# A graph layer on one core: where the first edge gathers read, where they land, and how many may wait

### Which function is being tuned?

```python
xn = _layernorm(x, axis=-1)
# _L0_gnn_ref(xn, ...)
W = jnp.einsum('rb,bio->rio', comp, basis)
h_all = jnp.einsum('ni,rio->nro', node_feats, W)
msgs = h_all[src, edge_types]
agg = jax.ops.segment_sum(msgs, dst, num_segments=node_feats.shape[0])
...
x = x + _L0_gnn_ref(xn, src, dst, ...) + _L0_mix_ref(xn[None], ...)[0]
x = x + _L0_ffn_ref(_layernorm(x, axis=-1)[None], ...)[0]
```

### Which lines change?

The first 24 gathers (octets 0 to 2) read x itself, as soon as the source indices are in SBUF. They are put between the building of constants on GpSimd. VectorE takes the statistics of the rows where they landed, and ScalarE normalises them in place. The gathers of octets 0 to 23 land in a ring of 32 places inside the half of `acc` that is needed late; from octet 24 on they use `gath` as before. ScalarE, no longer GpSimd, clears `acc`, tile by tile beside the octets, and VectorE makes the constants' first fills. The test for the fallback path moves to octet 3. In the tail, the 53-row tile is gathered and stored as 64 rows, the store with indices past the bound for the rows that do not exist.

```diff
+HIGH = 16
+STAGE = KD * B * 4
+EARLY = 24
+RAW = 3
+NEAR, MIDDLE = 8, 33
+CLEAR = {0: 2, NEAR: HIGH, MIDDLE: NT}
+SPRAY = 16
+EDGE_ROWS = -(-LAST // SPRAY) * SPRAY
...
+def moved(t):
+    return P if t < NT - 1 else EDGE_ROWS
...
+        def place_of(n):
+            if n >= EARLY * OCT:
+                return gath[:, n % OCT, :]
+            c, i = divmod(n % STAGE, 4)
+            at = c * NPAD + HIGH * P + i * D
+            return acc_raw[:, at:at + D]
...
+            def gather(n):
+                table = x if n < RAW * OCT else xn_d
+                if n < EARLY * OCT:
+                    if n >= STAGE:
+                        pool.wait_ge(multiplied, n - STAGE + 1 + OCT)
+                    done = landed[n % STAGE // PAIR]
+                else:
+                    pool.wait_ge(multiplied, n + 1 if n >= (EARLY + 1) * OCT else n - STAGE + 1 + OCT)
+                    done = gathered[n % OCT]
+                g.indirect_dma_start(place_of(n), None, table,
+                                     bass.IndirectOffsetOnAxis(ap=src_i[:, n:n + 1], axis=0)).then_inc(done, 16)
...
+            pool.wait_ge(src_loaded, 16)
+            for n in range(0, 4):
+                gather(n)
...
-            for i in range(2, ZEROS):
-                zero_acc(i)
...
             def octet(q, beside, i):
-                for k in range(OCT):
-                    pool.wait_ge(multiplied, OCT * q + k + 1)
-                    g.indirect_dma_start(gath[:, k, :], None, xn_d,
-                                         bass.IndirectOffsetOnAxis(ap=src_i[:, OCT * q + k:OCT * q + k + 1], axis=0)).then_inc(gathered[k], 16)
+                if q >= RAW:
+                    for k in range(OCT):
+                        gather(OCT * q + k)
...
-                n = rows(t)
+                n = moved(t)
...
+                    g.indirect_dma_start(out, bass.IndirectOffsetOnAxis(ap=edge_i[0:n, :], axis=0),
+                                         token[0:n, t, D:2 * D], None, bounds_check=N - 1, oob_is_err=False).then_inc(f_stored, 16)
...
+            act.dma_start(src_i[:, :], src_t).then_inc(src_loaded, 16)
...
+            def clear_tile(t):
+                s.copy(acc[:, :, t * P:(t + 1) * P], blank[:, :].unsqueeze(1).to_broadcast([P, KD * B, P])).then_inc(acc_zeroed, 1)
...
+            def raw_root(o):
+                act.wait_ge(var_ready, GROUPS + o + 1)
+                act.wait_ge(raw_done, OCT * o) if o > 0 else None
+                s.activation(raw_rs[:, :], raw_mv[:, :, 1], ACT.Sqrt, bias=eps_col[:, :]).then_inc(std_ready, 1)
+
+            def raw_normalise(o):
+                act.wait_ge(rstd_ready, GROUPS + o + 1)
+                for k in range(OCT):
+                    row = place_of(OCT * o + k)
+                    s.activation(row, row, ACT.Identity, bias=raw_nmr[:, k:k + 1], scale=raw_rs[:, k:k + 1]).then_inc(raw_done, 1)
...
             def octet(q, beside, i):
+                if q + 1 < RAW:
+                    raw_root(q + 1)
+                    raw_normalise(q + 1)
+                if 2 + 2 * q < HIGH:
+                    clear_tile(2 + 2 * q)
+                    clear_tile(3 + 2 * q)
...
+                    if q == EARLY + 1:
+                        act.wait_ge(multiplied, (EARLY + 1) * OCT)
+                    for t in range(HIGH + 2 * (q - EARLY - 1), min(HIGH + 2 * (q - EARLY), NT)):
+                        clear_tile(t)
...
+                        if m == 0 and q < RAW:
+                            pe.wait_ge(raw_done, n + 1)
+                        elif m == 0 and q < EARLY:
+                            pe.wait_ge(landed[n % STAGE // PAIR], 16 * PAIR * (n // STAGE + 1))
+                        elif m == 0:
+                            pe.wait_ge(gathered[k], 16 * (q - EARLY) + 16)
...
+            def raw_statistics(o):
+                for k in range(OCT):
+                    v.wait_ge(landed[(OCT * o + k) // PAIR], 16 * PAIR)
+                    at = v_own.mark(d.bn_stats(raw_stats[:, k, :], place_of(OCT * o + k)))
+                own(at)
+                for k in range(OCT):
+                    at = v_own.mark(d.bn_aggr(raw_mv[:, k, :], raw_stats[:, k, :]))
+                own(at)
+                v.sem_inc(var_ready, 1)
...
             def octet(q, beside, i):
+                if q in CLEAR:
+                    v.wait_ge(acc_zeroed, CLEAR[q])
...
                 add_edges(q, 0, bases)
+                if q == RAW:
+                    judge()
+                if q + 1 < RAW:
+                    raw_statistics(q + 1)
...
+                if q + 1 < RAW:
+                    raw_scale(q + 1)
```

More of the change, by code:

```diff
@@ L54 @@
 TW = TC * P // TS
-ZEROS = 10
+HIGH = 16
[4 more added lines that the diff above has]
+CLEAR = {0: 2, NEAR: HIGH, MIDDLE: NT}
 EPS = 1e-5
+SPRAY = 16
+EDGE_ROWS = -(-LAST // SPRAY) * SPRAY
+BEYOND = 4096
 FT = 4
@@ L65 @@
 A_NODE = "each base is the least node number among its edges, and acc has a row's width of columns beyond the last node"
-assert TS * TG == P and TS * TW == TC * P and KD * B * NPAD % ZEROS == 0
+assert TS * TG == P and TS * TW == TC * P and HIGH * P + 4 * D <= NPAD and EARLY * OCT % STAGE == 0
 assert OCT == 4 * PAIR and ETAB % ROWG == 0 and NT % GROUPS == 0 and PAIRS % 2 == 0
@@ L144, in gps_layer @@
         idx_st = sb("idx_st", [P, 1], I32)
+        blank = sb("blank", [P, P])
+        raw_stats = sb("raw_stats", [P, OCT, 6])
+        raw_mv = sb("raw_mv", [P, OCT, 2])
+        raw_rs = sb("raw_rs", [P, OCT])
+        raw_nmr = sb("raw_nmr", [P, OCT])
         base_row = sb("base_row", [1, NWIN], I32)
@@ L190, in gps_layer @@
         late = sb("late", [1, 2], I32)
+        clear_to = sb("clear_to", [1, MIDDLE * OCT // PAIR], I32)
+        past = sb("past", [1, 2], I32)
         top = sb("top", [P, (PAIRS + 1) * KD])
@@ L239, in gps_layer @@
         tables_loaded = sem("tables_loaded")
+        src_loaded = sem("src_loaded")
         weights_loaded = sem("weights_loaded")
@@ L249, in gps_layer @@
         xn_stored = sem("xn_stored")
-        eps_made = sem("eps_made")
         var_ready = sem("var_ready")
         std_ready = sem("std_ready")
+        blanks_made = sem("blanks_made")
         consts_made = sem("consts_made")
@@ L273, in gps_layer @@
         gathered = [sem(f"gathered{k}") for k in range(OCT)]
+        landed = [sem(f"landed{k}") for k in range(STAGE // PAIR)]
+        raw_done = sem("raw_done")
         multiplied = sem("multiplied")
@@ L340, in gps_layer @@
         w2_loaded = sem("w2_loaded")
-        f_in = [sem(f"f_in{j}") for j in range(PAIRS + 1)]
         f_turned = sem("f_turned")
@@ L362, in gps_layer @@
         seg_base = rel[:, 2 * X:3 * X]
+        beyond = sb("beyond", [P, 1])
+        edge_i = sb("edge_i", [P, 1], I32)
         full = rel[:, 3 * X:4 * X]
@@ L538, in _ @@
             g = nc.gpsimd
-            at = p_own.mark(g.memset(spread_to, 0.0))
-            pool.wait_ge(p_own.sem, at)
+            def gather(n):
[9 more added lines that the diff above has]
+                                     bass.IndirectOffsetOnAxis(ap=src_i[:, n:n + 1], axis=0)).then_inc(done, 16)
+            pool.wait_ge(blanks_made, 1)
             g.affine_select(out=spread_to, in_=spread_to, compare_op=ALU.not_equal, fill=1.0, base=0,
                             pattern=[[-TG, TS], [-1, TG], [0, R]], channel_multiplier=1).then_inc(spread_made, 1)
[L544 to L548, removed]
+            g.affine_select(out=ident[:, :], in_=ident[:, :], compare_op=ALU.not_equal, fill=1.0, base=0,
+                            pattern=[[-1, P]], channel_multiplier=1).then_inc(consts_made, 1)
+            pool.wait_ge(src_loaded, 16)
+            for n in range(0, 4):
+                gather(n)
             at = p_own.mark(g.iota(part_i[:, :], pattern=[[0, 1]], base=0, channel_multiplier=1))
@@ L552, in _ @@
             at = p_own.mark(g.iota(iota_i[:, :], pattern=[[1, P]], base=0, channel_multiplier=0))
[L553 to L558, removed]
-            pool.wait_ge(p_own.sem, at)
-            g.affine_select(out=ident[:, :], in_=ident[:, :], compare_op=ALU.not_equal, fill=1.0, base=0,
-                            pattern=[[-1, P]], channel_multiplier=1).then_inc(consts_made, 1)
+            for n in range(4, 6):
+                gather(n)
+            pool.wait_ge(comp_loaded, 48)
+            rest_of = comp_diag[:, :, :].rearrange("p g b -> p (g b)")
+            diag = p_own.mark(g.tensor_tensor(comp_diag[:, :, :], comp_diag[:, :, :], comp_rep[:, :].unsqueeze(1).to_broadcast([P, TG, B]), ALU.mult))
+            for part in range(3):
+                pool.wait_ge(p_own.sem, diag)
+                ins = g.tensor_copy(comp3[:, part, :], rest_of)
+                if part < 2:
+                    diag = p_own.mark(ins)
+                    pool.wait_ge(p_own.sem, diag)
+                    diag = p_own.mark(g.tensor_tensor(rest_of, rest_of, comp3[:, part, :], ALU.subtract))
+                else:
+                    ins.then_inc(comp_split, 1)
```

(134 more changed lines are left out.)

### What did one profiled run look like?

One profiled execution on the slowest core, in us unless ns is written; L12 is line 12 of the kernel. 1 busy time (PEld: TensorE's weight loads), 2 busy tenths in 40 slices (PEclk: granted clock), 3 DMA queues, 4 the chain that ended last, 5 costly groups with the idle time before them and its releaser, 6 DMA issues.

```text
span 675.8 us, 10540 instructions
## 1 busy us (share of the span) xinstructions
PE 567.0 (84%) x3190; PEld 452.4 (67%) x3191; DVE 388.4 (57%) x1305; ACT 164.7 (24%) x354; POOL 465.1 (69%) x479
## 2 busy tenths in 40 slices
PE   1688887889998977889999999998999992399990
PEld 1577675667667666667787877876878761276870
DVE  5855554433433434646667776777576767526682
ACT  3720001000000001102334243342242461154430
POOL 9877777777777777777777777777777600473354
PEclk9989998999999998799999999999999995599895
DMA  7743333333333354334444444544444409463121
GB/s 240 229 141 103 105 105 103 105 106 102 105 106 102 104 161 134 103 104 128 125 142 138 138 147 125 148 137 138 125 148 124 142 35 263 115 199 96 48 72 60
DMA packets 41873, 85.35 MB, mean 126 GB/s; under 512 B 11280, under 2 KB 23506, under 8 KB 41619
## 3 DMA queue, kind: packets, MB, share of 16 engines
q0 software_dynamic: 22576, 61.01, 31.0%
q1 hardware_dynamic: 18372, 22.95, 10.7%
q10 hardware_dynamic: 864, 0.65, 0.3%
HBM read 71.77 MB, written 12.80 MB: 125 GB/s over the span
## 4 chain that ended last, share of the span: by engine, by line
PE 47%; POOL 20%; DMA 18%; issue 8%; DVE 5%; ACT 1%; POOLq 0%; SPq 0%; DVEq 0%; ACTq 0%
PE ps L881 19%; POOL gath L598 17%; DMA gath<-xn_d,src_i 14%; PE ps L943 10%; PE ps L932 6%; PE ps L1149 3%; PE ps L1158 3%; POOL both L625 2%; DMA both<-rows_d,inv_i 2%; PE ps L909 2%; DMA both<-in_x 1%; PE ps L966 1%; PE ps L933 1%; DVE stats L1224 1%; DMA xn_d<-both 1%
## 5 line engine op out<-in xcount | busy, mean ns | idle before, releaser
L598 POOL DMA_INDIRECT gath<-xn_d,src_i x392 | 385.0, 982 | 122.5 <-issue 97.3
L881 PE MATMUL ps<-wmat,gath 128*128 128x144 f32 x1568 | 262.3, 303 | 44.5 <-DMA gath<-xn_d,src_i 42.6
L881 PEld LDWEIGHTS ps<-wmat,gath 128*128 128x128 f32 x1568 | 219.7, 193 | 83.8 <-DMA gath<-xn_d,src_i 54.1
L1285 DVE TENSOR_TENSOR wmat<-hit,wts 128x576 f32<-128x576 f32 x100 | 76.1, 761 | 153.8 <-PE ps L881 153.7
L1310 DVE TENSOR_TENSOR acc_raw<-acc_raw,ps 128x144 f32 x392 | 100.8, 299 | 49.8 <-PE ps L881 48.7
L625 POOL DMA_INDIRECT both<-rows_d,inv_i x25 | 24.7, 987 | 50.6 <-DVE inv_i L1562 42.5
L943 PE MATMUL ps<-wk_et,acc_raw 128*128 128x256 f32 (+1 forms) x200 | 51.2, 380 | 0.0
L943 PE MATMUL ps<-wq_wv,acc_raw 128*128 128x256 f32 (+1 forms) x200 | 51.0, 379 | 0.0
L932 PE MATMUL ps<-cmat,both 128*128 128x512 f32 (+1 forms) x100 | 47.1, 594 | 0.0
L638 POOL DMA_INDIRECT out<-both,inv_i x25 | 25.9, 1035 | 29.3 <-issue 22.7
L1600 DVE TENSOR_SCALAR acc_raw<-ps,wts 128x256 f32<-128x256 f32 x56 | 24.5, 479 | 26.2 <-PE ps L1158 26.2
(11 more groups left out here) (206 smaller groups left out, 591.6 us busy)
## 6 DMA issues: line engine op xcount, KB each, us to landing
gath<-xn_d,src_i POOLq DMA_INDIRECT x392, 2.8
rows_d<-both SPq DMA_DIRECT2D x24, 256.0 KB, 2.1
both<-in_x SPq DMA_DIRECT2D x24, 128.0 KB
both<-in_x SPq DMA_DIRECT2D x4, 640.0 KB, 10.0
xn_d<-both SPq DMA_DIRECT2D x4, 640.0 KB
acc_raw<-in_w_t SPq DMA_DIRECT2D x1, 2080.0 KB
acc_raw<-in_w_t SPq DMA_DIRECT2D x1, 2048.0 KB, 7.3
both<-in_x SPq DMA_DIRECT2D x1, 512.0 KB
```

Source lines behind the costliest of these rows:

```text
L598: g.indirect_dma_start(gath[:, k, :], None, xn_d, bass.IndirectOffsetOnAxis(ap=src_i[:, OCT * q + k:OCT * q + k + 1], axis=0)).then_inc(ga ...
L881: ins = t_.matmul(ps_edge[quarter][:, m * B * WIN:(m + 1) * B * WIN], gath[:, k, m * P:(m + 1) * P], wmat[:, k, :, :].rearrange("p b w -> ...
L1285: d.tensor_tensor(wmat[:, half * w:half * w + w, :, :], hit[:, :, :].unsqueeze(2).to_broadcast([P, w, B, WIN]), wts[:, :, cut].rearrange(" ...
```

### How fast was the old version?

| what | value |
|---|---|
| median of 3 runs | 677.21 us |
| the profiled execution: its span (a time of its own is not listed beside it) | 675.8 us |
| the three timed runs | 675.47, 677.21, 682.39 us |
| PE, DVE, ACT, POOL busy | 567.0, 388.4, 164.7, 465.1 us |
| 392 gathers by POOL (line 598) | 385.0 us, 982 ns each; idle before them 122.5 us, of it 97.3 issue |
| zeroing of `acc` by POOL (line 572) | 21.8 us |
| one tile row normalised by ACT (line 672); its statistics by DVE (line 1224) | 593 ns; 415 ns |
| issue of the last store ends | 667.51 + 1.56 us |

### Did it help?

New time over old: 0.956, so faster.

The kernel takes 648.45 us, the median of 4 runs (647.72 to 650.65), against 677.54 us for the kernel before on the same chip (4 runs): a ratio of 0.956, interval 0.951 to 0.960. The profiled execution took 648.73 us, its span is 647.0 us.

What follows compares the result with a forecast made beforehand. GpSimd's gather stream was taken to bound the kernel up to octet 24, TensorE the chain stage. From 677 us, 17 for the earlier octet 25 and 7 for the tail gave 653 us, range 642 to 667.

Steps and rivals of the forecast that it cites:

- gather 24 at 43 us and gather 200 at 263 us: GpSimd's stream: early gathers beside the normalisation put gather 24 at 43 instead of 64.5 us, gather 200 about 21 us earlier.
- the 8 us given to them: Start of GpSimd's stream: building the constants, still on GpSimd, takes about 8 us among the first 24 gathers.
- The gain up to the chain stage: Front, up to octet 25: with stalls it starts near 271 us, a gain of 17 us.
- The stalls of some 8 us: Before octet 25: stalls move its start from the limits' 263 us to near 271 us.
- the two limits of 263 us: Before octet 25: GpSimd's gathers at 1.25 us and TensorE's octets at 8.1, later 8.6 us both end at 263 us.
- The price of octets 0 to 2: Start of the products: statistics and ScalarE passes in a row make these octets 11 us each from about 43 us.
- it comes no earlier: After the raw octets: octet 3 starts near 76 us, no earlier than before.
- The catching up: TensorE from octet 3 on: 8.1 us an octet for four octets, then 8.6 us for 18.
- The chain stage passed the gain on: Chain stage, where TensorE is the limit: it carries the 17 us through; clears on ScalarE fit in its idle time.
- The unfavourable case of 685 us: Serial start and cold stalls hold octet 25 back by 25 us, clears delay the chain: 685 us; slower given 0.04.
- The tail: End of the kernel: 64 rows return 4 us at the last gather, the last store 2 to 4 more; 7 us counted.
- The store's term: Tail: the last store returns 2 to 4 us more, beside the 4 us of the last gather.

### Why the prediction came out right, and which steps missed

653 us were forecast, with a range of 642 to 667, and 648.45 us were measured. The mechanism was the forecast one; several of its terms were mis-sized.

**The cause.** The gain is the early start. GpSimd takes about 1.25 us for a gather and sets the pace up to the chain stage. Before, it cleared memory for 21.8 us, then waited 3.25 us for the stored rows, and its first gather ran at 34.45 us; in the change 24 of its 392 gathers were issued by 40.26 us. Gather 200 ran 21.8 us earlier than before, the last one 21.9 us. With all gathers on the stored rows, but the ring, the clears on ScalarE and the 64 rows kept, the kernel took 675.8 us, the kernel before 676.1 us beside it; with the early start 648.45 us. Ring and clears without it brought the stream nothing: from its first gather to gather 200 it took 254.2 us, and 253.7 before. No run reads x early with the clears left on GpSimd, so what their move is worth beside it is not measured.

The prediction named this and expected gather 24 at 43 us and gather 200 at 263 us; they ran at 40.26 and 266.30 us. The constants between the first 24 took less than the 8 us given to them: from 5.39 to 40.26 us are 34.9 us, of which 24 x 1.25 = 30 are the gathers. The 176 gathers between took 226.0 us instead of 220, 1.28 us each and not 1.25.

**The gain up to the chain stage was sized too small.** 17 us were forecast: octet 25 at 271 us, where the kernel before was taken to be at 288 us. It began at 269.16 us, and before at 290.96 us, so the gain was 21.8 us. Two terms are off. The kernel before was placed 3.0 us too early, as its gathers took 1.27 us each up to gather 200 and not 1.25. The stalls of some 8 us on top of the two limits of 263 us were 6.2 us.

**The price of octets 0 to 2 was seen, and is hidden.** They were given 11 us each and took 11.3, 10.0 and 7.6: TensorE began them at 40.72, 52.05 and 62.03 us, and octet 3 at 69.66 us, not at the forecast 76. Before, octet 3 began at 68.13 us, so that it comes no earlier held. In the stretch from 30 to 75 us TensorE did 120 matmuls of edges, just as many as before. The catching up was faster than forecast: 7.4 us an octet, not 8.1, so that between 75 and 130 us it did 240 matmuls instead of 173. With the normalisation of the raw rows left out, the kernel took 647.52 us, 0.9 us less, which is within the spread of the runs.

**The ring carries it.** The prediction did not price the ring. With 16 places instead of 32 the kernel took 661.49 us: gather 16 stood 12.84 us for a place, and 13.0 us of the gain went. It needs both: reading x early, and room to land it before the products start.

**The chain stage passed the gain on,** as forecast: 21.8 us at gather 200, 21.9 at the last. TensorE is busy 50.0 of 50 us there, and the clears on ScalarE cost nothing that shows. The unfavourable case of 685 us did not come; its sum, 653 + 25 = 678, had left 7 us for the clears without working them out.

**The tail: 7 us forecast, 6.9 in the two traces, and in part by luck.** The forecast had 4 us from the last gather by expert, by 64 rows instead of 53, and 2 to 4 from the last store. The gather's own time came out as forecast: its rows landed 8.0 us after its start before, 7.8 us with the tile put back to 53 rows, and 3.4 us with 64. The step that failed is that this whole difference was counted as time of the kernel. TensorE had products of earlier tiles to do meanwhile, and waited for the 53 rows only 1.02 us before and 0.92 us with them put back; up to the start of the last store 64 rows return 1.4 us. The store's term held: it landed after 5.7 us with 53 rows and 2.2 us with 64, which returns 2.4 us at the end. Together these are 3.8 us in the traces; between the medians of the kernel with 53 rows and with 64 it is 653.22 - 648.45 = 4.8 us. The other 3.1 of the 6.9 us are not of the row form: in the traced execution of the kernel before, TensorE's granted clock stood at 0.50, its level of 1.2 GHz, from 621.9 to 628.6 us, just behind its wait, and it did 51 products in 11.62 us where it did 71 at a clock of 1.00 with 53 rows put back. Why it fell in the one and not in the other stays open.

The Trainium skill, "DMA: Bandwidth & Descriptors", section "Why a DMA increments its semaphore by 16 and not by 1", says that a transfer is spread over the largest number of DMA engines, up to 16, that divides the slowest dimension of both its sides, which would be one for 53 rows and 16 for 64. Both transfers agree with it: the gather landed after 7.8 and 8.0 us with 53 rows and 3.4 with 64, the store after 5.7 and 2.2 us.

**One cost was not seen at all.** The rows are normalised and stored later than before: with all gathers on stored rows, the first ran at 39.80 us, before the change at 34.45. In that trace the last passes on ScalarE begin at 28.5 us where they began at 23.2. VectorE now compares the edge types between the groups' statistics, which is the likely reason; it was read from the traces, not tried. The raw gathers cover it: gather 24 waited for nothing.

### What carries over to other kernels?

When one engine's stream of issues sets the pace, look for its entries that need not wait for what the rest waits for, and start them first; each such entry is worth at most its issue time. Here 24 entries of about 1.25 us brought 21.8 us. Give them places to land up to the moment when the consumer starts, or the stream stops at the first full ring. A slow start of the consumer is forgiven if it is faster than the stream afterwards: price it at the point where the two meet again, not where it happens. And price a slow transfer by the wait of the engine that needs it, not by its own length: here a gather that was 4.7 us longer cost TensorE a wait of about 1 us.

### What did the runs show of the hardware that was not expected?

A busy time is not a fixed amount of work. From 75 to 109 us, with the clock at 1.00 in both kernels, the products of edges show 18.90 us for 107 matmuls before, 177 ns each, and 21.78 us for 152 after, 143 ns each, when the operands lay ready; the octet worked out from the busy share of the starved stage (8.1 us) was therefore too long (7.4).

The raw gathers share the DMA engines with the loading of x: in the first 35 us the DMA share was 0.92 and 273 GB/s, against 0.73 and 227 before, and their median landing was 5.4 us, twice the 2.8 us of later ones. GpSimd's pace did not change, 0.98 us a gather. The Trainium skill, "Perfetto Trace Analysis", section "DMA Instruction — SWDGE (GPSIMD)", says that such an instruction's span ends when its descriptors are written, not when the data has moved; the trace agrees, as the landing doubled and the span stayed.
